# First attention chain rearranged: standardisation set on VectorE, MAX8 moved up, A + Aᵀ summed in PSUM, router gate after the first up product

## The chip, the cores and the metric

One core of one Trainium2 chip runs the whole program. The metric is device time in microseconds (us) of one execution. The engines are PE (TensorE, matrix products; PEld is its weight load), DVE (VectorE), ACT (ScalarE), POOL (GpSimd) and SP (SyncE, which issues DMAs). Each engine works through its own list of instructions in order and waits on semaphores.

## The reference

The inputs are four batches of 512 rows: `x` (512 wide) and `ctx_512` (128 wide). For each batch:

```python
Q = (ctx @ Wq.T) in 4 heads;  K = (ctx @ Wk.T) in 4 heads
sim = einsum('bhnd,bhmd->bnm', Q, K) / (sqrt(32) * 4)        # 512 x 512
threshold = the 153rd largest value of each row of sim
A = sigmoid(sim) * (sim >= threshold)
A = (A + A.T) * 0.5
x = x + (1 - gamma) * layernorm(x) + gamma * A                # gamma = sigmoid(gamma_raw)
z = layernorm(x)
scores = softmax(z @ gate_w.T)          # 8 experts, the best 2 of each row
y = sum over the chosen experts of weight * (silu(z @ w1[e]) * (z @ w3[e])) @ w2[e]
shared = (silu(z @ sw1) * (z @ sw3)) @ sw2                    # 704 wide
x = x + y + shared
```

## The kernel before

The program has three parts. An opening computes the attention of batch 0 up to its normed rows. A loop over the four batches then computes the shared expert of batch b while the attention of batch b + 1 runs beside it. Last comes a loop over 39 tiles of 128 (row, expert) pairs.

A tile is 128 of a batch's 512 rows; NT = 4. A batch's attention is this chain:

- PE: `turn_ctx` transposes the context, `query` and `similar` make the similarities in four PSUM banks (four products of 128 x 512 in float32).
- DVE: `sim_stats` takes mean and variance of each row. POOL: `standard` turns them, in seven small instructions, into a scale and a bias that standardise the row; five more make what `tanh` needs. ACT: `keep_sims` writes the four standardised tiles S.
- DVE and ACT: six rounds of halving find each row's threshold to within a few entries. DVE's `halve` counts tiles 0 and 1, ACT's `count` tiles 2 and 3, independently.
- DVE: `pick` marks the entries under the found bound, POOL: `put_entries` multiplies them by S, DVE: `pick_rank` works out which rank is wanted (seven groups of small instructions), takes the eight largest of each row (MAX8), chooses the threshold and passes a branch that redoes rows that were missed.
- ACT: `tanh` of S into A; POOL: `sigmoid` (one affine step); DVE: `mask` sets entries under the threshold to zero.
- PE: `turn_a` transposes A, 16 blocks of 128 x 128, into banks 0 to 3; POOL: `add_a` adds A to x; DVE: `join` adds the transposed banks to x and takes the row statistics.
- POOL: `normed` makes scale and bias and writes z tiles 0 and 1, ACT writes tiles 2 and 3. PE: `turn_z` transposes z; ACT and DVE split it in a high and a low half-precision part (`turn_z`, `low_z`).

The shared expert of a batch is six up products (`shared_up`, steps s = 0 to 5, each 24 products of 128 x 512 in half precision, the last one 12), each followed by `silu` on ACT and `hidden` on DVE, and then four down products (`shared_down`, steps 6 to 9). Product c + 2 waits for `hidden` of product c, since they share banks. `gate` makes the router's logits (48 narrow products).

The shared expert's weights are split in a high part (ACT, `high_shared`) and a low part (DVE, `low_shared`) after their norm is known (`gram_shared`, `sum_squares`, `cross_squares`, `spread_squares`, `norm`, `scale`). The squares of the routed experts' weights are summed on ACT (`square_expert`, 16 of them); SQUARES says at which step of batch 0 each of them stands.

The order on every engine is written out by hand. The pieces of the next batch's halving that run in the loop are placed by two tables: TAIL (rounds 0 to 3 of batch b + 2 beside the down products) and HEAD (rounds 4 and 5 of batch b + 1 beside up product 0: round 4 ahead of `silu` and `hidden`, round 5 behind them). Batch 1 has no tail before it, so its rounds 0 to 3 stand ahead of the loop.

## Time and profile before

| | us |
|---|---|
| median of 3 runs | 634.36 |
| lowest and highest of them | 633.35 and 636.12 |
| the profiled execution | 630.8 |
| its span, first to last instruction | 629.0 |
| PE busy in the span | 554.3 (88%) |
| DVE busy | 328.9 (52%) |
| POOL busy | 257.0 (41%) |
| ACT busy | 234.2 (37%) |

The profiled execution is 1.8 us longer than its span and 3.6 us shorter than the median. Busy shares are averages over three parts with different limits, so what an edit is worth has to be read in the stretch where it stands. In the profile's rows, a line such as L878 is a line of the kernel; names after it are the tile written and the tiles read. `room` holds S, A and z; `arena` holds x, zT and the split shared weights; `w_sb` holds the raw weights; `ps` is PSUM.

### The profile page before, as it was taken

Reading aid. Unit: us, or ns where it says so; the run is one execution under the profiler, and the core shown is the slowest. Engines: PE = TensorE matmul, PEld = TensorE weight load, DVE = VectorE, ACT = ScalarE, POOL = GpSimd, SP = SyncE. Lnnn points to the kernel's source line nnn. Section 1 sums busy time; section 2 is a strip of 40 time slices with the busy share of each in tenths; the row PEclk is TensorE's granted clock in tenths of the full one; section 3 lists DMA queues with packets and bytes.
Section 4 is the critical chain, followed back from the end, with each engine's and each line's share of the span. In section 5 each row is a group of like instructions: output and inputs, shape, how many; then the busy total and the mean of one; then the engine's idle time right before and its main releaser. Section 6 shows DMA issues by size and latency. Waiting matters only on the chain.

```text
span 629.0 us, 9449 instructions
## 1 busy us (share of the span) xinstructions
PE 554.3 (88%) x2707; PEld 304.7 (48%) x2708; DVE 328.9 (52%) x748; ACT 234.2 (37%) x478; POOL 257.0 (41%) x362
## 2 busy tenths in 40 slices
PE   6616777999879999999698999999999999999990
PEld 3604323444343544444353565666566556656650
DVE  2889878657876688569974122223222322222220
ACT  1798843695335743356302121112112211221110
POOL 2546234612484058315304244344444434443422
PEclk9956788999998999999699999999999999999996
DMA  8990200323001210140503444434434443444332
GB/s 285 367 392 6 85 0 5 135 83 134 1 1 67 94 42 0 68 159 1 183 2 133 143 76 78 81 67 77 82 74 69 81 84 67 72 79 83 52 50 33
DMA packets 31115, 56.45 MB, mean 90 GB/s; under 512 B 2280, under 2 KB 12776, under 8 KB 31088
## 3 DMA queue, kind: packets, MB, share of 16 engines
q0 software_dynamic: 8736, 20.45, 18.4%
q1 hardware_dynamic: 20240, 34.62, 15.4%
q10 hardware_dynamic: 2112, 1.05, 0.6%
q8 instruction: 13, 0.21, 0.1%
q14 instruction: 14, 0.11, 0.1%
HBM read 37.24 MB, written 18.87 MB: 89 GB/s over the span
## 4 chain that ended last, share of the span: by engine, by line
PE 63%; DVE 19%; issue 4%; DMA 3%; POOL 3%; ACT 3%; DVEq 0%; POOLq 0%; ACTq 0%
PE ps L1386 22%; PE ps L1403 15%; PE ps L1313 12%; PE ps L1302 5%; PE ps L1325 3%; DMA out<-room,ridx 2%; DVE junk L799 2%; PE ps L1395 2%; PE ps L1235 2%; DVE room L818 2%; DVE top L836 2%; DVE arena L950 1%; ACT room L602 1%; PE ps L1320 1%; DVE room L878 1%
## 5 line engine op out<-in xcount | busy, mean ns | idle before, releaser
L1386 PE MATMUL ps<-w_sb,room 128*128 x936 | 146.0, 312 | 2.7 <-DVE room L1088 2.7
L1302 PE MATMUL ps<-arena 128*128 128x512 f16 x528 | 122.0, 392 | 9.7 <-DVE arena L950 9.0
L1386 PEld LDWEIGHTS ps<-w_sb,room 128*128 128x128 f16 x936 | 91.2, 98 | 68.7 <-issue 24.6
L1403 PE MATMUL ps<-arena,room 128*128 (+1 forms) x234 | 106.8, 593 | 0.0
L715 ACT ACTIVATE room<-ps,scl 128x352 f32<-128x352 f32 x39 | 21.6, 555 | 212.3 <-PE ps L1386 212.3
L1183 DVE SCALAR_TENSOR_TENSOR room<-ps,scl,room 128x352 f32<-128x352 f32 x39 | 22.8, 584 | 132.4 <-ACT room L715 132.4
L1313 PE MATMUL ps<-sw_sb,arena 128*128 128x512 f32 x192 | 90.5, 615 | 0.0
L1302 PEld LDWEIGHTS ps<-arena 128*128 128x128 f16 x528 | 52.3, 100 | 75.6 <-DVE arena L950 11.4
L518 POOL DMA_INDIRECT out<-room,ridx x39 | 62.5, 1603 | 62.8 <-DVE room L1192 62.0
L505 POOL DMA_INDIRECT room<-z_rows,gidx x39 | 40.9, 1049 | 60.1 <-PE ps L1325 57.6
L1192 DVE TENSOR_SCALAR room<-ps,room 128x512 f32<-128x512 f32 x39 | 29.3, 751 | 66.3 <-PE ps L1403 60.4
L1403 PEld LDWEIGHTS ps<-arena,room 128*128 128x128 f32 (+1 forms) x234 | 41.6, 191 | 37.8 <-issue 37.8
L1313 PEld LDWEIGHTS ps<-sw_sb,arena 128*128 128x128 f32 x192 | 35.1, 194 | 49.4 <-issue 49.2
L419 POOL TENSOR_TENSOR room<-room 128x512 f32<-128x512 f32 x16 | 20.3, 1296 | 52.4 <-DVE room L818 52.4
L499 POOL COPY gidx<-tokid 128x1 int32 (+1 forms) x39 | 28.6, 734 | 21.5 <-DVE tokid L1080 21.0
L799 DVE TENSOR_SCALAR_CACHE_REDUCE junk<-room,tD 128x512 uint8<-128x512 f32 x48 | 33.8, 741 | 4.9 <-ACT room L574 4.4
L602 ACT ACTIVATE room<-room,tD 128x512 f32<-128x512 f32 x48 | 34.3, 716 | 0.7
L659 ACT ACTIVATE arena<-ps,scl 128x512 f32<-128x512 f32 (+1 forms) x24 | 16.4, 683 | 47.0 <-DVE arena L950 22.1
L430 POOL TENSOR_TENSOR w_sb<-w_sb 128x1408 f16<-128x1408 f32 x6 | 17.3, 2877 | 28.2 <-ACT w_sb L651 28.2
L513 POOL COPY ridx<-room 128x1 int32 (+1 forms) x39 | 7.1, 183 | 50.6 <-DMA out<-room,ridx 50.6
L1088 DVE TENSOR_TENSOR room<-ps,room 128x512 f16<-128x512 f32 x39 | 26.6, 681 | 0.1
L950 DVE SCALAR_TENSOR_TENSOR arena<-ps,scl,arena 128x512 f32<-128x512 f32 (+1 forms) x24 | 18.0, 749 | 16.2 <-ACT arena L659 16.0
(204 smaller groups left out, 712.3 us busy)
## 6 DMA issues: line engine op xcount, KB each, us to landing
w_sb<-in_L_ffn_w SPq DMA_DIRECT2D x16, 704.0 KB, 7.2
arena<-in_x SPq DMA_DIRECT2D x4, 1024.0 KB, 9.1
z_rows<-room SPq DMA_DIRECT2D x4, 1024.0 KB, 4.3
out<-arena SPq DMA_DIRECT2D x4, 1024.0 KB, 4.5
arena<-in_L_ffn_w SPq DMA_DIRECT2D x8, 512.0 KB, 5.2
w_sb<-in_L_ffn_sw SPq DMA_DIRECT2D x2, 1408.0 KB, 9.0
arena<-in_L_ffn_w SPq DMA_DIRECT2D x8, 192.0 KB, 5.7
sw_sb<-in_L_ffn_sw SPq DMA_DIRECT2D x1, 1280.0 KB, 16.1
```

Of the source, the lines that this page charges most:

```text
L499: gp.tensor_copy(gidx[par][:], tokid[:, bass.ds(j, 1)]).then_inc(sm("gidx_made"), 1)
L505: gp.indirect_dma_start(out=zg[par], out_offset=None, in_=z_dram[:], in_offset=bass.IndirectOffsetOnAxis(ap=gidx[par][:], axis=0)).then_in ...
L518: gp.indirect_dma_start(out=out[:], out_offset=bass.IndirectOffsetOnAxis(ap=ridx[:], axis=0), in_=ysb[par], in_offset=None, compute_op=ALU ...
L602: act_follow(act.activation(count_junk[t - at[0]], S[:, t, :], ACT.Sign, bias=tD[:, t:t + 1], scale=-1.0, accum_out=cnt[:, t:t + 1]))
L799: follow(dve.tensor_scalar(junk[:, t, :], S[:, t, :], tD[:, t:t + 1], None, ALU.is_ge, ALU.add, accum_out=cnt[:, t:t + 1]))
L950: dve.scalar_tensor_tensor(hgs[P - m:P, c, :], bank(gate_at)[P - m:P], scl[P - m:P, 0, 1:2], silu_part[P - m:P], ALU.mult, ALU.mult).then_ ...
L1088: dve.tensor_tensor(zgT[par][:, 1], bank(EZ).rearrange("p (k n) -> p k n", k=KC), zgT[par][:, 0], ALU.subtract).then_inc(sm("zgT_done"), 1)
L1192: dve.tensor_scalar(ysb[par], bank(EY + par), weight, None, ALU.mult).then_inc(sm("y_done"), 1)
L1302: ins = pe.matmul(bank(HG0 + 2 * (c % 2) + a), w, zT[b % 2][:, hz, k, :], start=(k == 0 and hw == hz), stop=(k == KC - 1 and hw == 1))
L1313: ins = pe.matmul(bank(HG0 + t), hgs[P - m:P, c, t * P:(t + 1) * P], sw2_sb[P - m:P, c, :], start=(c == 0), stop=(c == SC - 1))
L1386: ins = pe.matmul(bank(EH + 2 * par + a)[:, 0:FI], zgT[par][:, hz, k, :], w13_v[:, bass.ds(e + E * a, 1), k, hw, :].rearrange("p a i -> p ...
L1403: ins = pe.matmul(bank(EY + par), hgT[par][0:m, c, :], w2_v[0:m, bass.ds(e, 1), c, :].rearrange("p a n -> p (a n)"), start=(c == 0), stop= ...
```

## The change

The edits concern batch 0's attention, and batch 1's where it overlaps batch 0.

- Standardisation of batches 0 and 1: DVE does the arithmetic (`standard_spread`, `standard_set`), POOL does the power in between (`root`) and the five instructions for tanh behind it (`standard_tail`).
- Batch 0's S: DVE's new `keep_sims` writes tiles 0 and 1, ACT writes tiles 2 and 3.
- `stats1(0)`, the statistics of x, moves from ahead of batch 0's halving into its rounds 0 and 1; `scale(0)` moves from behind round 5 to behind `mask(0)`.
- `pick_rank(0)` takes its four MAX8 ahead of its small instructions.
- `add_a(0)` on POOL is gone. `turn_a(0)` adds A itself to the banks: 16 products of 128 x 128 against the identity where transposes stood, and four products of 128 x 512 with the identity. They are plain accumulating products.
- `similar(1)` stands ahead of `turn_a(0)`, not behind it. The squares' sum uses other banks (NORM, CROSS).
- `normed(0)` on POOL subtracts the mean and multiplies by the root; DVE makes ACT's bias, behind a wait for the root.
- Up product 0 of batch 0 waits only for two of batch 1's sim banks to be read, and takes the high parts first. `gate(0)` and `logits(0)` come behind it.
- Batch 1: rounds 0 to 2 ahead of the loop, rounds 3 to 5 behind `silu` and `hidden` of product 0.
- Of the 16 squares, 4 stand ahead of `high_shared` (9 stood behind it), 12 at steps 1 to 6.

```diff
-        NORM = 7
+        NORM, CROSS = 6, 1
+        DVE_SIMS = (0, 1)
...
-        HEAD = (4, 5)
+        FRONT = (0, 1, 2)
+        HEAD = ([], [4], [4], [4])
+        REST = ([3, 4, 5], [5], [5], [5])
...
-        EARLY_SQUARES = 9
-        SQUARES = [None] * EARLY_SQUARES + [(0, s) for s in (4, 5, 5, 5, 6, 6, 6)]
+        EARLY_SQUARES = 4
+        SQUARES = [None] * EARLY_SQUARES + [(0, s) for s in (1, 2, 2, 3, 3, 4, 4, 4, 5, 6, 6, 6)]
...
+            def standard_spread(b):
+                dve.wait_ge(sm("stats3"), NT * (b + 1))
+                if b:
+                    dve.wait_ge(sm("tanh_set"), b)
+                link(dve.tensor_tensor(sc3[:, 5, :], mv3[:, :, 0], mv3[:, :, 0], ALU.mult))
+                link(dve.tensor_scalar(sc3[:, 6, :], sc3[:, 5, :], 1e-10, 1e-37, ALU.mult, ALU.add))
+                dve.scalar_tensor_tensor(sc3[:, 4, :], mv3[:, :, 1], SPREAD ** -2, sc3[:, 6, :], ALU.mult, ALU.add).then_inc(sm("spread_set"), 1)
+
+            def standard_set(b):
+                RS, BIAS = 0, 1
+                dve.wait_ge(sm("root_set"), b + 1)
+                link(dve.scalar_tensor_tensor(sc3[:, 5, :], sc3[:, RS, :], -1.0, mv3[:, :, 0], ALU.mult, ALU.mult))
+                dve.tensor_scalar(sc3[:, BIAS, :], sc3[:, 5, :], SHIFT, None, ALU.add).then_inc(sm("standard_set"), 1)
+
+            def keep_sims():
+                dve.wait_ge(sm("standard_set"), 1)
+                for t in DVE_SIMS:
+                    dve.tensor_scalar(S[:, t, :], bank(sim_bank(0, t)), sc3[:, 0, t:t + 1], sc3[:, 1, t:t + 1],
+                                      ALU.mult, ALU.add).then_inc(sm("sim_done"), 1)
...
             sim_stats(0)
+            standard_spread(0)
             set_gamma()
-            stats1(0)
+            standard_set(0)
+            keep_sims()
             start_halving(0)
             for i in range(HALVINGS):
                 halve(0, i)
-                if i == 2:
+                if i < 2:
+                    stats1(0, range(2 * i, 2 * i + 2))
+                if i == 3:
                     sum_squares(0)
-                if i == 3:
-                    spread_squares(0)
-                if i == 5:
-                    scale(0)
             pick(0)
+            spread_squares(0)
             pick_rank(0)
             mask(0)
+            scale(0)
             join(0)
             sim_stats(1)
-            dve.wait_ge(sm("norm_set"), 1)
+            standard_spread(1)
             low_gate()
+            standard_set(1)
             low_shared(0)
+            low_z(0)
             low_shared(1)
-            low_z(0)
-            logits(0)
             start_halving(1)
-            for i in range(HEAD[0]):
+            for i in FRONT:
                 halve(1, i)
...
+                if b == 0:
+                    dve.wait_ge(sm("rows_root"), 1)
+                    dve.scalar_tensor_tensor(sc2[:, 2, :], sc2[:, 1, :], -1.0, mv2[:, :, 0], ALU.mult, ALU.mult).then_inc(sm("norm_set"), 1)
...
+                    if b == 0:
+
+                        if j < NT - 1:
+                            pe.matmul(bank(j), ident[:], A[:, j, :], start=True, stop=False)
+                            for i in range(j):
+                                pe.matmul(bank(j)[:, i * P:(i + 1) * P], A[:, i, j * P:(j + 1) * P], ident[:], start=False, stop=False)
+                        for t in range(j + 1):
+                            last = j == NT - 1
+                            if last and t == j:
+                                pe.matmul(bank(j), ident[:], A[:, j, :], start=True, stop=False)
+                                for i in range(j):
+                                    pe.matmul(bank(j)[:, i * P:(i + 1) * P], A[:, i, j * P:(j + 1) * P], ident[:], start=False, stop=False)
+                            ins = pe.matmul(bank(t)[:, j * P:(j + 1) * P], A[:, j, t * P:(t + 1) * P], ident[:], start=False, stop=last)
...
+                if (b, c) == (0, 0):
+                    pe.wait_ge(sm("sim_done"), NT + 2)
+                    for hw, hz in ((0, 0), (1, 0), (0, 1)):
+                        if hw:
+                            pe.wait_ge(sm("sw_low"), 3)
...
-            cross_squares(0)
             turn_ctx(1)
+            cross_squares(0)
             query(1)
+            similar(1)
             turn_a(0)
-            similar(1)
             turn_z(0)
-            pe.wait_ge(sm("sw_low"), 1)
-            gate(0)
```

Three places show how instructions move. The first is PE's list between the shared weights' norm and the transposes of z, before the change; L1251 is `cross_squares`, L1228 `query`, L1259 `turn_a`, L1235 `similar`, L1275 `turn_z`.

```order
L1251 MATMUL ps<-wnorm,arena 128x1
L1221 MATMUL ps<-ident,room 128x128 x4
L1228 MATMUL ps<-room,qk 128x512
L1259 MATMUL ps<-ident,room 128x128 x16
L1235 MATMUL ps<-room 128x512 x4
L1275 MATMUL ps<-ident,room 128x128 x16
```

This is the same place after the change, as far as the third tile of A; L1296 is `similar(1)`, L1322, L1324 and L1331 are `turn_a(0)`.

```order
L1282 MATMUL ps<-ident,room 128x128 x4
L1312 MATMUL ps<-wnorm,arena 128x1
L1289 MATMUL ps<-room,qk 128x512
L1296 MATMUL ps<-room 128x512 x4
L1322 MATMUL ps<-room,ident 128x512
L1331 MATMUL ps<-ident,room 128x128
L1322 MATMUL ps<-room,ident 128x512
L1324 MATMUL ps<-ident,room 128x128
L1331 MATMUL ps<-ident,room 128x128 x2
L1322 MATMUL ps<-room,ident 128x512
L1324 MATMUL ps<-ident,room 128x128 x2
L1331 MATMUL ps<-ident,room 128x128 x6
```

`similar(1)` has moved ahead of `turn_a(0)`, and four products of 128 x 512 stand among the blocks.

The second place is DVE's list from `pick(0)` to the MAX8 of `pick_rank(0)`, before the change (L818 and L817 are `pick`, L836 the MAX8).

```order
L818 TENSOR_SCALAR room,cnt<-room,thr 128x512 x2
L817 TENSOR_SCALAR thr<-tD 128x2
L818 TENSOR_SCALAR room,cnt<-room,thr 128x512 x2
L824 TENSOR_SCALAR okc<-cnt 128x4
L825 TENSOR_TENSOR oh<-iota_e,okc 128x32
L827 TENSOR_REDUCE arena<-oh 128x1
L829 TENSOR_SCALAR arena<-arena 128x1
L830 STREAM_TRANSPOSE arena<-arena 128x32
L831 TENSOR_REDUCE arena<-arena 128x1
L833 COPY arena<-arena 1x1 x4
L836 MAX top<-room 128x8 x4
```

After the change the same stretch on DVE reads as follows (L863 is `pick`, L960 `spread_squares(0)`, L871 the MAX8).

```order
L863 TENSOR_SCALAR room,cnt<-room,thr 128x512 x2
L960 COPY wnorm<-ps 128x1
L871 MAX top<-room 128x8 x4
L876 TENSOR_SCALAR okc<-cnt 128x4
L877 TENSOR_TENSOR oh<-iota_e,okc 128x32
L879 TENSOR_REDUCE arena<-oh 128x1
L881 TENSOR_SCALAR arena<-arena 128x1
L882 STREAM_TRANSPOSE arena<-arena 128x32
L883 TENSOR_REDUCE arena<-arena 128x1
L885 COPY arena<-arena 1x1 x4
```

The MAX8 follow `pick` at once, and the small instructions come behind them.

The third place is DVE's list around `hidden(0, 0)` (L950), before the change; L926 is a `low_shared`, L799 to L804 a round of batch 1's halving.

```order
L926 SCALAR_TENSOR_TENSOR arena<-w_sb,scl,arena 128x4x128 x2
L799 TENSOR_SCALAR junk,cnt<-room,tD 128x512 x2
L803 TENSOR_SCALAR okc<-cnt 128x2
L804 SCALAR_TENSOR_TENSOR tD<-okc,tD 128x2
L950 SCALAR_TENSOR_TENSOR arena<-ps,scl,arena 128x512
L799 TENSOR_SCALAR junk,cnt<-room,tD 128x512 x2
```

After the change the same place on DVE reads as follows; L1007 is `hidden(0, 0)`, L998 `logits(0)`.

```order
L983 SCALAR_TENSOR_TENSOR arena<-w_sb,scl,arena 128x4x128 x2
L1007 SCALAR_TENSOR_TENSOR arena<-ps,scl,arena 128x512
L998 TENSOR_SCALAR lg<-ps,scl 128x32
L844 TENSOR_SCALAR junk,cnt<-room,tD 128x512 x2
L848 TENSOR_SCALAR okc<-cnt 128x2
L849 SCALAR_TENSOR_TENSOR tD<-okc,tD 128x2
```

Two rounds have moved from ahead of `hidden(0, 0)` to behind it, and `logits(0)` with them.

## Rows read from the trace of the kernel before

**Rows 1.** The page: span, and the shares of the chain that ended last.

```profile
span 629.0 us, 9449 instructions
...
PE 63%; DVE 19%; issue 4%; DMA 3%; POOL 3%; ACT 3%; DVEq 0%; POOLq 0%; ACTq 0%
```

**Rows 2.** Stretches: length, busy us of PE, PEld, DVE, ACT, POOL, clock, DMA.

```profile
69.20:109.20 40.00, 32.27 (x120) 12.78 (x120) 34.15 (x88) 20.36 (x52) 12.02 (x14) 0.86 0.00 1
109.20:148.70 39.50, 39.47 (x180) 19.30 (x180) 22.56 (x57) 29.99 (x63) 14.53 (x26) 1.00 0.33 116
```

**Rows 3.** Timeline of the opening up to batch 0's counts (start, us, engine, line).

```profile
16.89 1.06 POOL L406 TENSOR_TENSOR sc<-sc,mhalf 128x4 f32<-128x4 f32 x1
...
18.61 0.78 ACT L574 ACTIVATE room<-ps,sc 128x512 f32<-128x512 f32 x1 [9.04 <-POOL sc L408]
...
21.43 0.75 DVE L799 TENSOR_SCALAR_CACHE_REDUCE junk<-room,tD 128x512 uint8<-128x512 f32 x1 [1.62 <-ACT room L574]
...
35.70 0.56 ACT L552 COPY room<-ps 128x512 f32<-128x512 f32 x1
```

**Rows 4.** Groups by line and shape, 0 to 130 us: the statistics of x.

```profile
L781 DVE BATCH_NORM_STATS2 st<-arena 128x6 f32<-128x512 f32 x8 | 5.3, 666 | 0.6 <-DMA arena<-in_x 0.6
```

**Rows 5.** Timeline of batch 0 from `pick` to the row statistics.

```profile
36.06 4.96 POOL L419 TENSOR_TENSOR room<-room 128x512 f32<-128x512 f32 x4 [4.94 <-DVE room L818]
...
38.85 0.97 DVE L824 TENSOR_SCALAR okc<-cnt 128x4 f32<-128x4 f32 x1
...
42.67 2.47 DVE L836 MAX8 top<-room 128x8 f32<-128x512 f32 x4
...
47.22 4.78 DVE L878 SCALAR_TENSOR_TENSOR room<-room,thr 128x512 f32<-128x512 f32 x4 [1.27 <-POOL room L425]
...
48.06 6.32 POOL L436 TENSOR_TENSOR arena<-arena,room 128x512 f32<-128x512 f32 x4 [0.70 <-DVE room L878]
...
52.05 1.11 PE L1259 MATMUL ps<-ident,room 128*128 128x128 f32 x4 [0.57 <-DVE room L878]
...
58.18 0.18 DVE L888 BATCH_NORM_AGGREGATE mv<-st 128x2 f32<-128x6 f32 x1
```

**Rows 6.** Timeline of PE: float32 products, transposes of z, up products.

```profile
14.51 9.76 PE L1246 MATMUL ps<-w_sb 128*128 128x128 f32 x86
...
52.96 5.53 PE L1235 MATMUL ps<-room 128*128 128x512 f32 x8
...
61.45 1.94 PE L1275 MATMUL ps<-ident,room 128*128 128x128 f32 x16 [2.96 <-POOL room L461]
...
67.30 1.42 PE L1284 MATMUL ps<-gw,arena 128*128 128x8 f16 x48 [3.91 <-DVE arena L937]
...
69.18 12.86 PE L1302 MATMUL ps<-arena 128*128 128x512 f16 x48 [0.45 <-ACT room L574]
...
120.33 3.70 PE L1235 MATMUL ps<-room 128*128 128x512 f32 x8
```

**Rows 7.** Stretches of one microsecond; the number before the last two is the granted clock.

```profile
67.00:68.00 1.00, 0.70 (x27) 0.73 (x28) 0.16 (x1) 1.00 (x3) 0.55 (x3) 0.54 0.12 35
...
73.00:74.00 1.00, 1.00 (x4) 0.43 (x3) 1.00 (x3) 0.90 (x5) 0.00 (x0) 0.54 0.00 0
```

**Rows 8.** Timeline of DVE in batch 1's attention, beside batch 0's up products.

```profile
93.26 0.15 DVE L824 TENSOR_SCALAR okc<-cnt 128x4 f32<-128x4 f32 x1
...
95.25 2.47 DVE L836 MAX8 top<-room 128x8 f32<-128x512 f32 x4
...
104.93 2.71 DVE L878 SCALAR_TENSOR_TENSOR room<-room,thr 128x512 f32<-128x512 f32 x4
...
108.34 0.74 DVE L950 SCALAR_TENSOR_TENSOR arena<-ps,scl,arena 128x512 f32<-128x512 f32 x1
```

**Rows 9.** DVE's waits, 55 to 109.2 us: line, releaser, us in total, times, longest.

```profile
DVE arena L950 <- ACT arena L659: 3.5, 1, 3.5
DVE lg L941 <- PE ps L1284: 1.6, 1, 1.6
```

More of the change, by code:

```diff
@@ L467, in low_experts @@
                         low_expert(g)
-            standard(0)
+            gp.wait_ge(sm("spread_set"), 1)
+            root(0)
+            standard_tail(0)
             blend(0)
+            put_entries(0)
             norm(0)
-            put_entries(0)
             sigmoid(0)
-            add_a(0)
             normed(0)
-            standard(1)
+            gp.wait_ge(sm("spread_set"), 2)
+            root(1)
+            standard_tail(1)
             for b in range(B):
@@ L568, in keep_sims @@
             def keep_sims(b):
-                for t in range(NT):
+                for t in range(len(DVE_SIMS) if b == 0 else 0, NT):
                     act.wait_ge(sm("sim_made"), NT * b + t + 1)
@@ L674, in _ @@
                 square_expert(n)
+            high_shared()
             normed(0)
@@ L685, in _ @@
                     if s == 0 and b + 1 < B:
-                        count(b + 1, HEAD[0])
+                        for i in HEAD[b]:
+                            count(b + 1, i)
                     if s < SC:
@@ L694, in _ @@
                         if s == 0:
-                            count(b + 1, HEAD[1])
+                            for i in REST[b]:
+                                count(b + 1, i)
                         if s == 1:
@@ L776, in _, with stats1 @@
             follow(dve.memset(missed, 0.0))
-            def stats1(b):
+            def stats1(b, tiles=range(NT)):
                 dve.wait_ge(sm(f"x_in{b % 2}"), 16 * (b // 2 + 1))
-                for t in range(NT):
+                for t in tiles:
                     link(dve.bn_stats(st1[:, t, :], x1[b % 2][:, t, :]))
@@ L1127, in _ @@
                         if s == 0 and b + 1 < B:
-                            halve(b + 1, HEAD[0])
+                            for i in HEAD[b]:
+                                halve(b + 1, i)
                         hidden(b, s)
+                        if (b, s) == (0, 0):
+                            logits(0)
                     else:
@@ L1250, in cross_squares @@
                 pe.wait_ge(sm("squares_summed"), which + 1)
-                pe.matmul(bank(NORM)[:, 0:1], ones, wnorm[:, which, 0:1], start=True, stop=True).then_inc(sm("squares_crossed"), 1)
+                pe.matmul(bank(CROSS)[:, 0:1], ones, wnorm[:, which, 0:1], start=True, stop=True).then_inc(sm("squares_crossed"), 1)
             def turn_a(b):
@@ L1293, in shared_up @@
                     pe.wait_ge(sm("y_added"), NT * b)
+                if (b, c) == (0, 0):
[3 more added lines that the diff above has]
+                            pe.wait_ge(sm("sw_low"), 3)
+                        for k in range(KC):
+                            if hz:
+                                pe.wait_ge(sm("zT_done"), k + 1)
+                            elif not hw:
+                                pe.wait_ge(sm("zT_high"), k + 1)
+                            for a in range(2):
+                                ins = pe.matmul(bank(HG0 + a), sw13_v[:, a, k, hw, 0:P], zT[0][:, hz, k, :],
+                                                start=(k == 0 and hw == hz), stop=(k == KC - 1 and hz == 1))
+                    ins.then_inc(sm("s_up"), 1)
+                    return
                 if b == 0:
@@ L1350, in _ @@
                         shared_up(b, s)
+                        if (b, s) == (0, 0):
+                            gate(0)
                         if s == SC - 1 and b + 2 < B:
```

68 lines of the change are left out of this document (44 added, 24 removed).

## Prediction

> **What bounds the kernel now.** I read the page first. The span is 629.0 us, and the chain that ended last lies on PE for 63% of it and on DVE for 19% [rows 1]. The change touches only the opening and batch 0's up products, so I went on to the busy time by stretch. From 69.2 to 109.2 us DVE works 34.15 of 40.00 us and PE runs at a mean granted clock of 0.86; from 109.2 to 148.7 us PE works 39.47 of 39.50 us [rows 2]. So there are two stretches that the change can shorten: the opening, a chain that passes from engine to engine, and the up products of batch 0, which are paced by DVE's list. The marker that I forecast is the end of `hidden(0, 3)` at 109.08 us (L950, 108.34 + 0.74) [rows 8]. Behind it PE is full and its work is the same, so what that marker gains or loses is carried on to the end.
>
> DVE's list is in order, so I split the way to the marker at the end of batch 0's row statistics, 58.36 us (L888) [rows 5]. From there to the marker is 50.72 us. In it DVE idles 3.5 us ahead of `hidden(0, 0)`, waiting for `silu`, and 1.6 us ahead of `logits(0)` [rows 9].
>
> **The change, part by part.**
>
> *Until the halving.* Before, S waits for POOL's chain, and ACT then writes four tiles at 0.78 us; DVE starts to count at 21.43 us [rows 3]. Now the power (1.06 us) stays on POOL, five DVE instructions at about 0.2 us stand for six POOL ones at about 0.3, and ACT and DVE write two tiles each. That saves two tiles, 1.4 us, and some 0.5 us of the chain: the count starts about 1.9 us earlier, near 19.5 us. DVE's way of doing a tile from PSUM is not in the trace as such; the nearest row is L950, one pass over 512 columns from PSUM, 0.74 us [rows 8], and I take that.
>
> *During the halving.* The statistics of x used to run while DVE waited for S. They now stand in rounds 0 and 1: 4 x (0.67 + 0.18) = 3.4 us [rows 4, 5]. `scale(0)` leaves the list: five instructions like the 0.15 us L824, about 0.2 with their hand-over, 1.0 us [rows 8]. On DVE: -1.9 + 3.4 - 1.0 = +0.5, less 0.2 for the copy of `spread_squares` that goes behind `pick`: `pick` is 0.3 us later, not earlier. ACT's rounds end 1.9 us earlier, at 33.8 instead of 35.70 [rows 3], but DVE is what `pick` waits for. So the first edit by itself gives nothing: the cover of the statistics has been taken away. Bounds: 0.5 us earlier to 0.8 us later.
>
> *From pick to the masks.* `pick` ends about 39.2 us. POOL's `put_entries` takes 4.96 us and ends at 41.02 [rows 5], now 41.3. Before, DVE's small instructions filled that time, slowly (the first took 0.97 us against 0.15 in batch 1, where POOL was idle [rows 5, 8]), and the MAX8 came at 42.67. Now three MAX8 run beside POOL and the fourth ends at 41.3 + 0.7 = 42.0, 3.1 us earlier than 45.14. Behind them come the small instructions, undisturbed 95.25 - 93.26 = 1.99 us [rows 8], and from the MAX8's end to the first mask the old 47.22 - 45.14 = 2.08 us with the branch [rows 5]. Masks start at 42.0 + 2.0 + 2.1 = 46.1 us, 1.1 us earlier. Without `add_a` beside them the four masks should take the 2.71 us of batch 1, not 4.78 [rows 5, 8]. The last mask ends at 48.8 us, 3.2 us earlier than 52.00.
>
> What speaks against the move is POOL's `sigmoid`, which now runs beside the small instructions. The row says that a DVE instruction beside POOL can grow by 0.8 us (0.97 against 0.15); two of them would cost 1.6 us. The Trainium skill, "SBUF — State Buffer", "Who interferes with whom", says that a DVE instruction with two SBUF inputs contends with a GpSimd instruction that reads SBUF, that whoever issues first holds the shared ports for its whole instruction, and that one with a single SBUF input (outside the two-port modes) does not contend. By it the masks gain their 2.07 us, the MAX8 run free beside `put_entries`, and `oh8` (L825, L838 before) may each wait for one `sigmoid` instruction; the trace agrees for the masks. No row shows a MAX8 beside POOL.
>
> *The sum A + Aᵀ on PE.* This is the price of losing `add_a`. A plain float32 product takes two passes: 86 passes of 128 columns in 9.76 us for 43 products, 0.113 us a pass, and 8 of 512 columns in 3.70 us for four [rows 6], both at the full clock. `turn_a(0)` is then 3.70 + 32 x 0.113 = 7.3 us instead of 16 one-pass transposes, of which only the last four, 1.11 us, stood behind the last mask [rows 5]. PE starts behind the first mask, 46.9 us, has work without a gap and ends at 54.2; the last `join` ends at about 55.0 and the row statistics 0.2 us earlier than before, at 58.2. So PE gives back 3.0 of the 3.2 us. At half the clock these products take twice as long, 14.6 us; that is the first rival.
>
> *From the row statistics to the marker.* What goes are the two idles, 3.5 + 1.6 = 5.1 us [rows 9]. What comes: a wait for POOL's root in `join(0)`, about 1.5 us (one small instruction, a power of 1.06 as in L406 [rows 3], hand-over), with `sim_stats(1)` queued behind it; a wait for POOL's power in `standard_set(1)`, 1.2 us less the 0.3 of `low_gate` that stands in it, with `low_shared` and `low_z` queued behind; six small instructions, 1.2 us; and a rest of the wait for `silu(0, 0)`, 0.5 us, since ACT now has three rounds ahead of it instead of five (a round is (35.70 - 21.43) / 6 = 2.4 us [rows 3]). That is 4.1 to 4.4 us; I take 4.4. The stretch gets 0.7 us shorter. `silu(0, 0)` and up product 0 come 3 to 5 us earlier, but the three rounds that were ahead of `hidden(0, 0)` are now behind it, on the same DVE list; that is why almost nothing of this reaches `hidden(0, 3)`. Bounds: 0.7 us longer (the waits full, one contended instruction more) to 5.1 us shorter (no new wait counts).
>
> *The squares.* Five more squares stand beside the up products. ACT works 20.36 of 40.00 us there [rows 2], and each `silu` has slack while DVE is late; nothing. If one delays `silu(0, 2)` it costs up to 1.5 us.
>
> **Sum.** -0.2 - 0.7 = -0.9 us: span 628.1, and with the 1.8 us around it 629.9 for the profiled execution. That one lies 3.6 us under the median of the runs; carried over to the median, 634.36 - 0.9 = 633.5 us. About 0.5%, 3.2 us, is what a measurement of this kernel can tell from no change, so I expect no difference to be seen.
>
> **The rivals.**
>
> 1. *The clock falls ahead of `turn_a(0)` (slower).* PE idles between `similar(1)` and the first mask. ACT's `keep_ctx(1)` is now at 33.8 us; with its 0.56, the query's two passes at half the clock (4 x 0.46 us), `keep_query` like `keep_ctx` and the hand-overs `similar(1)` starts about 37.2 us and needs the 5.53 us of L1235, part of it at the lower level [rows 6]: it ends at 42.7 to 44, and the gap is 2.9 to 4.2 us. In the trace a gap of 2.96 us was followed by transposes at the full level (16 in 1.94 us), and in the gap of 3.91 us ahead of `gate(0)` the clock fell: 0.54 in the microsecond at 67 [rows 6, 7]. Ours lies between. If it falls to 1.2 GHz and comes back as fast as behind 69.18, where the steady work had run 4.7 us when it rose at about 73.9 [rows 6, 7], 2.35 us are lost and the sum is +1.5: 635.9 us. If it stays down through all 14.6 us, +6.4: 640.8 us. It decides as soon as more than 1.8 us of `turn_a(0)` run at half the clock. For it: the gap's length. Against it: `similar(1)` has just raised the clock.
> 2. *The rounds moved behind `hidden(0, 0)` are hidden after all (faster).* If DVE's new waits fall into time that it would have lost anyway, all 5.1 us come out: 634.36 - 0.2 - 5.1 = 629.1 us. For it: `hidden(0, 0)` itself comes some 4 us earlier. Against it: 34.15 of 40.00 us busy.
> 3. *The shared ports.* Two instructions of `pick_rank(0)` each wait for a POOL instruction, +1.6 us on the masks' start; PE passes it on in full: 633.5 + 1.6 = 635.1 us. By the page named above this is to be expected of the two with two SBUF inputs; the rows show the wait beside POOL's TENSOR_TENSOR only.
> 4. *A late `silu`*, as above: 634.9 us.
>
> **How the numbers follow.** Forecast 0.45, clock 0.25 (0.06 of it at the long end), hidden after all 0.18, ports 0.07, late `silu` 0.05. The likeliest is 633.5 us, by itself 631.5 to 635. Faster by over 0.5% (under 631.2) is rival 2 and 0.06 of the forecast's low edge: 0.24. Slower by over 0.5% (over 637.5) is the long end of rival 1 and the edges of rivals 1 and 3: 0.12. The rest, 0.64, lies within. The range reaches from between rival 2 and the forecast, 630.0, to just over the short end of rival 1, 637.0.
>
> **What would show it right or wrong.** Right: the first MAX8 starts before 40 us and the first mask near 46; the masks take about 2.7 us; `turn_a(0)` takes about 7 us at a granted clock of 1.00; the row statistics end near 58 us; up product 0 starts some 2 us earlier and `hidden(0, 0)` some 4 to 5; `hidden(0, 3)` ends near 108 us. The prediction is wrong if the clock reads 0.50 at 47 us, if `pick` starts before 34.5 us, or if `hidden(0, 3)` ends before 105 us.

## The result, and the profile after

| | before | after |
|---|---|---|
| median (13 runs each), us | 634.33 | 637.71 |
| lowest and highest | 633.25 and 636.12 | 634.38 and 639.4 |
| the profiled execution | 630.8 | 637.77 |
| its span | 629.0 | 635.3 |

The ratio is 1.0041 (95% interval 1.0025 to 1.0056): the change makes the kernel 3.4 us slower. I had forecast 633.5 us, 0.9 us faster, with a range up to 637.0. The time lies above that range, and the change went the other way.

The two traces differ by 6.3 us and the medians by 3.4. The trace of before was of an execution 3.6 us under its median; what was different in it comes out in the experiments. First the page of the changed kernel, its span and the shares of the chain that ended last (against [rows 1]):

```profile
span 635.3 us, 9483 instructions
...
PE 63%; DVE 20%; issue 5%; POOL 5%; DMA 3%; ACT 2%; DVEq 0%; POOLq 0%; ACTq 0%
```

POOL has 5% of the chain where it had 3%. The timeline of DVE, from the first count to the wait behind the row statistics (against [rows 3, 5]):

```profile
20.10 0.75 DVE L844 TENSOR_SCALAR_CACHE_REDUCE junk<-room,tD 128x512 uint8<-128x512 f32 x1
...
35.61 0.74 DVE L863 TENSOR_SCALAR_CACHE_REDUCE room<-room,thr 128x512 f32<-128x512 f32 x1
...
39.19 1.87 DVE L871 MAX8 top<-room 128x8 f32<-128x512 f32 x3
41.44 0.69 DVE L871 MAX8 top<-room 128x8 f32<-128x512 f32 x1 [0.38 <-POOL room L431]
42.05 0.68 DVE L876 TENSOR_SCALAR okc<-cnt 128x4 f32<-128x4 f32 x1
42.77 0.73 DVE L877 TENSOR_TENSOR oh<-iota_e,okc 128x32 f32<-128x32 f32 x1
...
47.15 2.74 DVE L929 SCALAR_TENSOR_TENSOR room<-room,thr 128x512 f32<-128x512 f32 x4 [1.27 <-issue]
...
56.96 0.69 DVE L938 TENSOR_TENSOR arena<-ps,arena 128x512 f32<-128x512 f32 x1 [0.26 <-PE ps L1331]
...
60.67 0.18 DVE L942 BATCH_NORM_AGGREGATE mv<-st 128x2 f32<-128x6 f32 x1
62.33 0.16 DVE L945 SCALAR_TENSOR_TENSOR sc<-sc,mv 128x4 f32<-128x4 f32 x1 [1.48 <-POOL sc L468]
```

Up to the MAX8 the forecast holds: `pick` ends near 39.2 us and three MAX8 run beside POOL's `put_entries` at 0.62 us each, as fast as with POOL idle in the kernel before (four in 2.47 us [rows 5]). Then two small instructions take 0.68 and 0.73 us. The masks start at 47.15 us, not at 46.1, and take 2.74 us as forecast. From there the row statistics need 13.7 us where 12.1 was forecast (46.1 to 58.2), and end at 60.85 instead of 58.36. The timeline of PE shows why:

```profile
37.73 5.51 PE L1296 MATMUL ps<-room 128*128 128x512 f32 x8 [0.68 <-ACT room L579]
47.96 1.84 PE L1322 MATMUL ps<-room,ident 128*128 128x512 f32 x2 [4.72 <-DVE room L929]
...
64.63 3.94 PE L1352 MATMUL ps<-ident,room 128*128 128x128 f32 x16 [7.71 <-POOL room L472]
71.42 2.09 PE L1383 MATMUL ps<-arena 128*128 128x512 f16 x6 [2.85 <-ACT room L597]
```

and the stretches of one microsecond around it, with the granted clock ahead of the last two numbers (1.00 is 2.4 GHz, 0.50 is 1.2 GHz):

```profile
47.00:48.00 1.00, 0.04 (x1) 0.04 (x1) 0.85 (x2) 0.91 (x3) 0.00 (x0) 1.00 0.11 39
48.00:49.00 1.00, 1.00 (x2) 0.51 (x3) 1.00 (x2) 1.00 (x2) 0.00 (x0) 0.62 0.00 1
49.00:50.00 1.00, 1.00 (x3) 0.48 (x3) 0.96 (x4) 0.03 (x1) 0.00 (x0) 0.50 0.00 0
50.00:51.00 1.00, 1.00 (x4) 0.48 (x3) 0.61 (x4) 0.25 (x1) 0.00 (x0) 0.50 0.00 0
51.00:52.00 1.00, 1.00 (x5) 0.52 (x4) 0.00 (x0) 1.00 (x1) 0.00 (x0) 0.68 0.00 0
52.00:53.00 1.00, 1.00 (x7) 0.74 (x6) 0.00 (x0) 1.00 (x1) 0.00 (x0) 1.00 0.00 0
```

`similar(1)` ends at 43.24 us (37.73 + 5.51), PE idles 4.72 us, starts the sum, and within a microsecond it runs at 1.2 GHz, until about 51.6 us. That is the first rival. The third thing is on POOL, in its timeline from `put_entries` to the z tiles:

```profile
36.45 4.96 POOL L431 TENSOR_TENSOR room<-room 128x512 f32<-128x512 f32 x4 [3.43 <-DVE room L863]
...
41.93 3.03 POOL L437 TENSOR_SCALAR room<-room,gam 128x512 f32<-128x512 f32 x4
...
62.40 4.15 POOL L472 TENSOR_SCALAR room<-arena,mv,sc 128x512 f32<-128x512 f32 x2
```

against the z tiles in the trace of before:

```profile
60.54 1.53 POOL L461 TENSOR_SCALAR room<-arena,sc 128x512 f32<-128x512 f32 x2
```

The `sigmoid` (L437) runs from 41.93 us, right beside the two slow small instructions, and the two z tiles, now as subtract and multiply, take 2.08 us each instead of 0.77. `turn_z(0)`, which waits for the first of them, starts at 64.63 (61.45 before) and takes 3.94 us instead of 1.94 [rows 6]. Beside the up products DVE is fuller than before, 36.23 of 40.23 us against 34.15 of 40.00, by the view of stretches (against [rows 2]):

```profile
71.42:111.65 40.23, 31.00 (x168) 13.57 (x168) 36.23 (x92) 28.57 (x63) 11.95 (x14) 0.87 0.00 1
```

The marker `hidden(0, 3)` ends at 111.65 us (109.08 before, [rows 8]). Behind it ACT has three squares in a row, which I had costed at nothing. ACT's timeline:

```profile
112.34 1.36 ACT L654 ACTIVATE arena<-w_sb 128x1408 f32<-128x1408 f32 x1
...
113.88 1.38 ACT L654 ACTIVATE arena<-w_sb 128x1408 f32<-128x1408 f32 x1
...
115.45 1.38 ACT L654 ACTIVATE arena<-w_sb 128x1408 f32<-128x1408 f32 x1
...
118.48 0.68 ACT L682 ACTIVATE arena<-ps,scl 64x512 f32<-64x512 f32 x1 [1.09 <-PE ps L1394]
```

and in the same place the clock falls once more, by the stretches:

```profile
112.00:114.00 2.00, 2.00 (x16) 2.00 (x15) 0.75 (x1) 1.91 (x4) 2.00 (x3) 0.77 0.75 199
114.00:116.00 2.00, 2.00 (x9) 1.29 (x8) 0.00 (x0) 1.91 (x3) 2.00 (x4) 0.50 1.07 398
```

Batch 0's first down product comes 4.25 us later than in the first trace, at 119.14 us against 114.89, of which 2.57 stood at the marker.

**My theory, with the sizes that the runs below gave:** the sum on PE (dearer than the `add_a` that it replaces, and at half the clock), POOL's subtract form, and ACT's squares (or the clock in the same place) cost 2.4, 1.3 and 0.9 us; the rest of the change saves about 1 us. **The rivals:** order at the port that POOL and DVE share, in batches 1 and 2; or the loss sits in `similar(1)`, moved away from `turn_z(0)`.

### The profile page after: what moved, and what is told of

The parts are those of the page before. It is cut to its first block, busy times and chain, and to the rows that moved or that the text cites. A ratio compares the mean times of both kernels' runs of the same rounds, so it can differ in the third digit from the quotient of the medians.

```text
span 635.3 us, 9483 instructions
## 1 busy us (share of the span) xinstructions
PE 560.9 (88%) x2731; PEld 309.2 (49%) x2732; DVE 333.8 (53%) x761; ACT 232.6 (37%) x476; POOL 246.6 (39%) x344
## 3 DMA queue, kind: packets, MB, share of 16 engines
q10 hardware_dynamic: 2112, 1.05, 0.6%
## 4 chain that ended last, share of the span: by engine, by line
PE 63%; DVE 20%; issue 5%; POOL 5%; DMA 3%; ACT 2%; DVEq 0%; POOLq 0%; ACTq 0%
PE ps L1476 22%; PE ps L1493 15%; PE ps L1405 9%; PE ps L1394 3%; DVE junk L844 3%; PE ps L1417 3%; PE ps L1296 2%; PE ps L1485 2%; DVE st L806 2%; DVE arena L1007 1%; PE ps L1352 1%; DMA out<-room,ridx 1%; DVE top L871 1%; DVE room L863 1%; POOL arena L448 1%
## 5 line engine op out<-in xcount | busy, mean ns | idle before, releaser
L1394 PE MATMUL ps<-arena 128*128 128x512 f16 x504 | 114.8, 388 | 11.0 <-DVE arena L1007 11.0
L1394 PEld LDWEIGHTS ps<-arena 128*128 128x128 f16 x504 | 49.8, 100 | 72.4 <-DVE arena L1007 13.0
L988 DVE SCALAR_TENSOR_TENSOR w_sb<-w_sb,scl 128x1408 f16<-128x1408 f32 x10 | 24.3, 2426 | 5.6 <-ACT w_sb L674 5.6
L1007 DVE SCALAR_TENSOR_TENSOR arena<-ps,scl,arena 128x512 f32<-128x512 f32 (+1 forms) x24 | 18.0, 749 | 16.4 <-ACT arena L682 16.1
```

What stands on the lines that cost most here:

```text
L1007: dve.scalar_tensor_tensor(hgs[P - m:P, c, :], bank(gate_at)[P - m:P], scl[P - m:P, 0, 1:2], silu_part[P - m:P], ALU.mult, ALU.mult).then_ ...
L1394: ins = pe.matmul(bank(HG0 + 2 * (c % 2) + a), w, zT[b % 2][:, hz, k, :], start=(k == 0 and hw == hz), stop=(k == KC - 1 and hw == 1))
```

## The experiments

The table splits each kernel's trace by its timeline rows: start of the first mask; from there to POOL's first instruction behind batch 0's row statistics; from there to the start of `hidden(0, 3)`; from there to the first down product of batch 0; from there to the start of the last `turn_z`. My forecast in the same form stands below it. Medians are of all runs of a kernel, ratios against runs of before on the same chip.

| kernel | first mask | to row statistics | to hidden(0,3) | to down product | to last turn_z | median | ratio, 95% interval |
|---|---|---|---|---|---|---|---|
| before | 47.22 | 11.24 | 49.88 | 6.55 | 146.03 | 634.33 | |
| ctl_before | 47.90 | 11.23 | 49.98 | 6.55 | 148.85 | one run, 634.49 | |
| after | 47.15 | 13.79 | 49.97 | 8.23 | 148.95 | 637.71 | 1.0041, 1.0025 to 1.0056 |
| ctl_after | 46.59 | 13.52 | 49.96 | 8.23 | 148.04 | 637.23 | 1.0051, 1.0032 to 1.0069 |
| warm_a | 46.87 | 12.10 | 49.95 | 7.49 | 148.02 | 636.21 | 1.0035, 1.0024 to 1.0047 |
| no_sum | 47.41 | 11.40 | 49.99 | 8.21 | 148.56 | 634.89 | 1.0011, 0.9994 to 1.0027 |
| z_affine | 47.06 | 13.77 | 48.62 | 7.49 | 148.47 | 635.7 | 1.0027, 1.0013 to 1.0042 |
| combo | 46.74 | 11.39 | 48.64 | 8.22 | 148.89 | 633.41 | 0.998, 0.9964 to 0.9996 |
| squares | 47.37 | 13.77 | 49.96 | 6.55 | 148.04 | 637.1 | 1.003, 1.0012 to 1.0049 |
| max8_only | 46.41 | 11.38 | 49.85 | 8.23 | 148.80 | 634.3 | 1.0006, 0.9987 to 1.0026 |
| port | 47.57 | 13.77 | 49.97 | 7.50 | 145.96 | 635.17 | 1.0, 0.9982 to 1.0018 |
| port_before | 48.06 | 11.24 | 49.97 | 6.55 | 147.05 | 632.42 | 0.998, 0.9958 to 1.0002 |
| best1 | 47.20 | 11.39 | 48.64 | 6.56 | 145.74 | 629.7 | 0.9943, 0.992 to 0.9966 |
| best2 | 47.41 | 11.40 | 47.99 | 6.55 | 146.77 | 630.3 | 0.9947, 0.9924 to 0.9969 |
| forecast | 46.1 | 12.2 | 49.2 | 6.55 | as before | 633.5 | |

### The changed kernel and the kernel before, once more

No edit in either.

> The changed kernel once more, unedited: a second trace of it. Theory 1 (the kernel is slower by what the opening lost and by TensorE's clock at turn_a(1), the same in every execution): 637.7 us, the clock at 0.50 in turn_a(0), row statistics at 60.9, marker hidden(0,3) at 111.6, product 5 of batch 0 at half clock again. Rival, the order at the shared port: the low_expert of VectorE beside add_a of GpSimd takes 4.63 and 6.17 us in one execution and 2.5 in another, by chance; then this trace has other durations there and the runs spread over some 5 us.

> The kernel before once more, unedited, for a second trace. Theory (the kernel before lets VectorE's low_expert in behind GpSimd's first add_a tile, the changed kernel only behind the fourth, in every execution): the third low_expert of batches 1 and 2 takes 2.45 and 2.5 us again, where five kernels with the change took 4.6 (once 3.2) and 6.17. Rival (chance): one of them takes over 4 us. The one profiled execution of before (630.8) lies under all its timed runs (632.8 to 636.5); by the rival that is because both instructions were lucky there.

Measured: the changed kernel gave 637.23 us, with the same second, third and fourth intervals as the first trace to 0.3 us. So the loss in the opening is there in both traces, and again in those of z_affine, squares and port, which leave the sum as it is (13.77 us each). The kernel before gave 634.49 us, and here I was wrong: its third `low_expert` took 4.67 us in batch 1 and 6.17 us in batch 2, as in the kernels with the change. The timelines of DVE and POOL in batch 2, first of the new trace of before:

```profile
249.41 4.92 POOL L436 TENSOR_TENSOR arena<-arena,room 128x512 f32<-128x512 f32 x4
...
249.65 6.17 DVE L931 SCALAR_TENSOR_TENSOR w_sb<-w_sb,scl 128x1408 f16<-128x1408 f32 x1 [0.81 <-ACT w_sb L651]
```

then of the trace that the prediction was made from:

```profile
247.53 6.33 POOL L436 TENSOR_TENSOR arena<-arena,room 128x512 f32<-128x512 f32 x4
...
247.77 2.51 DVE L931 SCALAR_TENSOR_TENSOR w_sb<-w_sb,scl 128x1408 f16<-128x1408 f32 x1 [0.81 <-ACT w_sb L651]
```

The same instructions, 0.24 us apart in both. Once DVE comes in behind POOL's first tile, once behind the fourth. This, 2.8 us in the last interval of the table (146.03 against 148.85), is most of what set the profiled execution of before under its median. It belongs to both kernels, so it is no cause of the difference between their medians.

### The clock ahead of the sum

```diff
             similar(1)
+            for i in range(5):
+                pe.matmul(bank(3), qT[:, 0:P], cT, start=True, stop=True)
             turn_a(0)
```

> Five extra products of 512 columns between similar(1) and turn_a(0), into a bank that is written afresh afterwards; their result is never read. Theory 1, part clock: TensorE is kept at work from 43.2 to 47.9 us, the granted clock stays 1.00 in turn_a(0), which takes 7.3 us instead of 9.0, and the row statistics end near 59 us instead of 60.85; some 1.8 us off the end, 635.9. Rival (the loss is GpSimd's z in the subtract form and VectorE's joins, not TensorE): the row statistics move by under 0.5 us and the time stays at 637.7. Second rival: the clock falls all the same, since the extra products end ahead of the first mask; no change.

Measured: 636.21 us, 1.0 to 1.5 us less than the two medians of the unedited changed kernel. That is about the spread of the runs, so the size is read from the trace. The clock stays up, by the stretches of this kernel:

```profile
47.00:49.00 2.00, 1.44 (x6) 0.85 (x6) 2.00 (x4) 1.66 (x4) 0.00 (x0) 1.00 0.04 15
49.00:51.00 2.00, 2.00 (x11) 1.28 (x10) 1.29 (x6) 0.53 (x1) 0.00 (x0) 1.00 0.00 0
```

and the way from the first mask to the row statistics is 12.10 us, within 0.1 of what the forecast had for the full clock. So the half clock costs 1.4 to 1.7 us there (13.52 and 13.79 against 12.10), and even without it the sum on PE is 0.9 us longer than the way by POOL (11.24).

### The sum back on POOL

```diff
             sigmoid(0)
+            add_a(0)
             normed(0)
...
-                    if b == 0:
-
-                        if j < NT - 1:
-                            pe.matmul(bank(j), ident[:], A[:, j, :], start=True, stop=False)
...
-                        continue
```

> The sum A + A^T goes back to GpSimd (its add_a(0) after the sigmoid), turn_a(0) is again 16 transposes. Theory 1, part sum: the row statistics end near 58.3 us as before instead of 60.85 (the half clock then costs 16 instructions only), and the time falls by 2.5 us to 635.2. Rival (add_a on GpSimd collides with pick_rank's small instructions and masks, as the sigmoid did, and gives it back): the masks end 1 to 2 us later, row statistics at 60 or above, the time stays within 1 us of 637.7.

Measured: 634.89 us, 2.3 to 2.8 us less than the changed kernel, and 11.40 us from mask to row statistics. The sum is the largest part of the loss. The clock is still at 0.50 from 49 us on in this kernel, as it is in the trace of before from 46 to 56 us, and it costs little here: with 16 transposes no wait for PE shows ahead of the joins. It is the 20 two-pass products that make the half clock dear.

### POOL's z tiles in the old form

```diff
-                if b == 0:
-                    for t in POOL_ROWS:
-                        gp.tensor_scalar(z[:, t, :], x1[0][:, t, :], mv2[:, t, 0:1], sc2[:, 1, t:t + 1],
-                                         ALU.subtract, ALU.mult).then_inc(sm("z_done"), 1)
-                    return
```

> GpSimd's two z tiles of batch 0 in the old form (multiply and add with the two per-row numbers that VectorE's last instruction of the join makes), the rest as in the changed kernel. Theory (the subtract form is what takes 2.08 us a tile): the tiles take 0.77 us each, the last z tile comes 2.6 us earlier on GpSimd, turn_z(0) ends 1.5 to 2 us earlier, and the time falls to 636.2. Rival (the 2.08 us are contention with the instruction beside it): the tiles take 2 us in the old form too, no change.

Measured: 635.7 us, 1.5 to 2.0 us less, at the edge of the spread; the trace is plainer. The group of the z tiles on POOL, 34 to 69 us (busy and mean ns, then idle), of this kernel:

```profile
L475 POOL TENSOR_SCALAR room<-arena,sc 128x512 f32<-128x512 f32 x2 | 1.5, 768 | 0.4 <-DVE sc L940 0.4
```

and of the changed kernel:

```profile
L472 POOL TENSOR_SCALAR room<-arena,mv,sc 128x512 f32<-128x512 f32 x2 | 4.2, 2084 | 0.1
```

768 against 2084 ns a tile, at the price of waiting 0.4 us for DVE's instruction. The way to `hidden(0, 3)` falls by 1.35 us, from 49.97 to 48.62. Whether the operations or the two source tiles of the scalars make the form slow was not separated.

### Both together

The two edits above in one kernel.

> The changed kernel with the sum back on GpSimd (no_sum) and GpSimd's z tiles in the multiply and add form (z_affine) together. Theory (two separate costs on one chain, 2.4 and 1.6 us): they add up, marker hidden(0,3) ends near 107.9 us and the time is 633.4, as before the change. Rival (they hide each other: with the sum on GpSimd its z tiles start later or VectorE paces): 634.5 to 635.

Measured: 633.41 us, as expected, and 0.9964 to 0.9996 of before, so 0.3 to 2.3 us faster. The costs are separate and add up. What is left of the change (MAX8 moved up, the standardisation on DVE, the gate behind the first up product) is worth about 1 us, although it still carries the squares.

### The squares

```diff
-        SQUARES = [None] * EARLY_SQUARES + [(0, s) for s in (1, 2, 2, 3, 3, 4, 4, 4, 5, 6, 6, 6)]
+        SQUARES = [None] * EARLY_SQUARES + [(0, s) for s in (1, 2, 2, 3, 3, 4, 5, 5, 5, 6, 6, 6)]
```

> The changed kernel with two of ScalarE's three expert squares of step 4 of batch 0 moved back to step 5. Theory (they stand ahead of keep_ctx and silu(0,5) and make the first shared down product 0.9 us late): hidden(0,5) follows hidden(0,3) by 6.6 us as before instead of 7.2 to 8.3, and the time falls by 0.6 to 0.9 us to 636.8. Rival (down products wait for something else, or step 5's squares now hold up the normed tiles): 637.5, no change.

Measured: the way from the marker to the first down product is 6.55 us, as in the kernel before. ACT's timeline of this kernel in that place:

```profile
112.52 1.37 ACT L654 ACTIVATE arena<-w_sb 128x1408 f32<-128x1408 f32 x1
...
113.88 0.57 ACT L575 COPY room<-ps 128x512 f32<-128x512 f32 x1
...
116.99 0.68 ACT L682 ACTIVATE arena<-ps,scl 64x512 f32<-64x512 f32 x1 [2.54 <-PE ps L1394]
```

`keep_ctx` (L575) follows one square, not three. Against the kernels with the full clock there and the squares unmoved (7.49, 7.49 and 7.50) it is 0.94 us. The time, 637.1, is only 0.1 to 0.6 us under the changed kernel, which the spread of the runs (634.38 to 639.19) does not tell from none or from 0.9: the trace shows the term, the times do not settle its size.

### MAX8 moved up, alone

The kernel before, with `tops()` ahead of the small instructions in `pick_rank(0)` and nothing else of the change.

```diff
+                def tops():
...
+                if b == 0:
+                    tops()
                 dve.wait_ge(sm("under_end"), NT * (b + 1))
...
-                for t in range(NT):
-                    dve.wait_ge(sm("entries_put"), NT * b + t + 1)
-                    dve.max(top8[:, t, :], A[:, t, :]).then_inc(sm("top_done"), 1)
+                if b:
+                    tops()
```

> The kernel before with one part of the change alone: MAX8 of batch 0 ahead of pick_rank's small instructions. The prediction's step (MAX8 runs freely beside GpSimd, the small instructions and the masks come 1.1 us earlier): MAX8 0.62 to 0.69 us a tile beside put_entries, first mask near 46.2 us, row statistics near 57.3, time 633.3. Rival (the small instructions now meet GpSimd's sigmoid at the shared port, 0.7 us each instead of 0.15): first mask at 46.9 or later, time within 0.5 us of 634.3.

Measured: 634.3 us, no difference from before (0.9987 to 1.0026). The timelines of DVE, POOL and ACT:

```profile
42.37 0.15 DVE L831 TENSOR_SCALAR okc<-cnt 128x4 f32<-128x4 f32 x1
42.55 0.19 DVE L832 TENSOR_TENSOR oh<-iota_e,okc 128x32 f32<-128x32 f32 x1
...
46.41 4.93 DVE L884 SCALAR_TENSOR_TENSOR room<-room,thr 128x512 f32<-128x512 f32 x4 [1.27 <-POOL room L425]
...
43.75 3.01 POOL L425 TENSOR_SCALAR room<-room,gam 128x512 f32<-128x512 f32 x4 [2.03 <-ACT room L584]
...
42.83 2.93 ACT L584 ACTIVATE room<-room,sc 128x512 f32<-128x512 f32 x4
```

and ACT's `tanh` in the changed kernel:

```profile
39.91 3.08 ACT L607 ACTIVATE room<-room,sc 128x512 f32<-128x512 f32 x4 [2.23 <-DVE top L871]
```

The masks start 0.8 and 1.5 us earlier than in the two traces of before. The two small instructions take 0.15 and 0.19 us, since here the `sigmoid` starts only at 43.75 us. It waits there for ACT's `tanh`, which stands behind `high_shared` (42.83 us); the change put `high_shared` behind `tanh` (39.91 us), and that brought the `sigmoid` beside the small instructions. From the start of `pick` to the first mask it is 10.5 us here (35.93 to 46.41), 12.0 in both traces of before and 11.5 in both of the changed kernel, a measure that the chance in the first microseconds does not touch. The forecast, 35.5 to 46.1, is 10.6. So the step itself does what I forecast. Why the time does not follow stays open: this trace has the half clock at `turn_a(1)` (0.50 from 110 to 113 us), and the way from the marker to the down product is 8.23 us instead of 6.55, which eats the gain; but one trace does not speak for twelve runs, and the interval holds a gain of 0.8 us.

### The order at the port

```diff
                     gp.wait_ge(sm("blended"), NT * b + t + 1)
+                    if b >= 2 and t == 1:
+                        gp.wait_ge(sm("w_low"), 3 * (b - 1))
                     gp.tensor_tensor(x1[b % 2][:, t, :], x1[b % 2][:, t, :], A[:, t, :], ALU.add).then_inc(sm("a_added"), 1)
```

> The changed kernel, with GpSimd's second add_a tile of batches 2 and 3 waiting for VectorE's low_expert of that round, so that VectorE goes first. Theory (the order at the port costs 1.6 us in batch 1 and 1.7 us in batch 2): low_expert takes at most 2.5 us in both, the last turn_z comes 1.7 to 3.3 us earlier, and the time falls to 635 (3.3 us if both count, 1.7 if batch 1's is hidden behind the shared products). Rival (VectorE's time is given back, since add_a's last tiles come later and the joins wait for them): under 0.7 us.

> The kernel before with the one edit of the run named port: GpSimd's second add_a tile of batches 2 and 3 waits for VectorE's low_expert. Theory (the loss at the port is in both kernels, and has nothing to do with the change; the first trace of before was an execution without it): low_expert 1.7 to 2.5 us in both batches and 2.2 us off the time, 632.1, the same gain as on the changed kernel (637.4 to 635.2). Rival (before mostly runs in the good order by itself): under 0.7 us, 633.7 or more.

Measured: 635.17 us on the changed kernel, 2.1 to 2.5 us less; 632.42 on the kernel before, 1.5 us less than the unedited one beside it (633.87), a ratio of 0.998 with an interval that just reaches 1. The timelines of DVE and POOL in batch 2, changed kernel with this edit:

```profile
251.18 1.26 POOL L450 TENSOR_TENSOR arena<-arena,room 128x512 f32<-128x512 f32 x1
...
251.41 2.51 DVE L990 SCALAR_TENSOR_TENSOR w_sb<-w_sb,scl 128x1408 f16<-128x1408 f32 x1 [0.81 <-ACT w_sb L676]
...
254.09 2.49 POOL L450 TENSOR_TENSOR arena<-arena,room 128x512 f32<-128x512 f32 x2 [1.65 <-DVE w_sb L990]
```

One wait on POOL gives the order that was luck in the first trace of before. On the way to the last `turn_z` it saves 2.1 to 3.0 us of the changed kernel's trace (145.96 against 148.04 and 148.95) and 1.8 of the other's (147.05 against 148.85). The two gains do not differ by more than the spread. The rival falls as an explanation of the change and stands as a cost of both.

### A faster version, and similar(1) put back

best1 is the changed kernel with the edits of no_sum, z_affine, port and squares; best2 has in addition

```diff
-            similar(1)
             turn_a(0)
+            similar(1)
```

> The changed kernel with four edits together: the sum on GpSimd, z tiles in the multiply and add form, add_a's second tile behind low_expert (port) and ScalarE's squares as in the run squares. Theory (four separate costs: 633.4 for the first two, 2.2 for the port, 0.4 for the squares): 630.8, some 0.55% under the kernel before. Rival (the port's gain is hidden once the opening is shorter): 632.5 or more.

> As best1, with TensorE's similar(1) behind turn_a(0) again, as in the kernel before. Theory (similar(1) keeps the granted clock at 1.00 for turn_z(0), which then takes 1.95 us instead of 3.65, and it costs nothing, since TensorE is idle between turn_a(0) and turn_z(0)): up product 0 starts 0.5 to 1.7 us earlier than in best1 and the time is 629.5. Rival (similar(1) is then later than VectorE wants its statistics, or VectorE's low parts pace up product 0): no change, 630.8, or up to 1 us slower.

Measured: best1 629.7 us, 0.9943 of before and so 0.3 to 0.8% faster. Against port_before, which has the same wait at the port, it is 2.7 us less (629.7 against 632.42): by the medians, that is what the rest of the change is worth with the sum and the z tiles put back and the squares moved. best2 630.3 us. `turn_z(0)` in best1:

```profile
61.24 3.65 PE L1331 MATMUL ps<-ident,room 128*128 128x128 f32 x16 [8.11 <-POOL room L477]
```

and in best2:

```profile
61.47 2.83 PE L1331 MATMUL ps<-ident,room 128*128 128x128 f32 x16 [3.55 <-POOL room L477]
```

It takes 2.83 us instead of 3.65 and `hidden(0, 3)` comes 0.65 us nearer, but the times do not differ. In the second trace of before, with `similar(1)` in that place, `turn_z(0)` took 3.36 us. So the last rival is worth 0.65 us in the trace, and nothing that the times can tell.

## Why the prediction was wrong

**The step that failed** is "*the sum A + Aᵀ on PE*": "`turn_a(0)` is then ... 7.3 us" at the full clock. The rival that I gave 0.25, the clock falling ahead of it, is what happened, at its short end: I had 2.35 us lost, and it is 1.4 to 1.7 (13.52 and 13.79 against 12.10). I took the gap as 2.9 to 4.2 us and it was 4.72, since the masks came 1.05 us later than forecast. So the sum cost 2.4 us where I had 0.96. `turn_a(0)` took 8.96 and 8.70 us in the two traces, and 7.27 in warm_a, where the clock stayed up: the products were counted rightly, the clock was not. That is 1.5 of the 4.2 us between 633.5 and 637.7, and by itself would have made 635.0. The rest lies at two places that I put at nothing: POOL's z tiles, 1.35 us, of which waits that I had taken too dear give 0.6 back, and the way behind the marker, 1.7 us in both traces, where the clock was at half (0.94 by three squares where it stayed up). My sign for the clock was 0.50 at 47 us; it read 0.50 from 49 us.

Point by point, for the changed kernel:

- *Until the halving, pick:* the count starts 1.3 us earlier (20.10 against 21.43), and `pick` 0.4 us later than before (35.23). Forecast 1.9 and 0.3: the start came 0.6 short, and `pick` was right, with nothing to show for the edit.
- *MAX8:* right; they run freely beside `put_entries`.
- *The small instructions:* rival 3 took part. Beside the `sigmoid` two of them took 1.41 us (0.68 + 0.73), against 0.34 us when the `sigmoid` started later (max8_only): 1.07 us. With it the masks start only 0.07 and 0.63 us earlier than in the trace that I read, not 1.1. I had named the `sigmoid` as what speaks against the move and gave it 0.07; what I had not read is that `tanh`, now ahead of `high_shared`, brings it forward. One of the two, L876, has one SBUF input. By the Trainium skill, "SBUF — State Buffer", "Who interferes with whom", such an instruction contends only in its two-port modes; no run here shows in which mode it ran.
- *The masks:* 2.74 us, right.
- *The sum on PE:* +2.3 to 2.6 us on the row statistics, where I had +0.96. Put back, it gives 2.3 to 2.8 us.
- *From the row statistics to the marker:* forecast -0.7, measured 0.0. Without the subtract form it is 48.62 against 49.88, so -1.3: the waits were together costed 0.6 us too dear, and the z tiles, which I took as unchanged, cost 1.35 (49.97 against 48.62). `turn_z(0)`, also taken as unchanged, took 3.94 and 3.83 us in the two traces; with `similar(1)` directly ahead of it, it took 1.94 and 3.36 in the two of before. `hidden(0, 0)` came 3.8 us nearer to the row statistics (21.07 us behind them, 24.83 before), and the rounds behind it took most of that up again, as forecast; the rival by which 5.1 us come out did not happen. Two rounds moved there, not the three that the prediction speaks of.
- *The squares:* forecast nothing, measured +0.94 in the traces with the full clock there. With the half clock the last `silu` waits for PE instead (1.09 us in ACT's rows above), and the two losses overlap: 8.23 in all. I had asked whether a square delays a `silu` of the up products while DVE is late. The place was behind the marker, where DVE is not late any more and `keep_ctx` and the last `silu` stand behind them. In max8_only the half clock alone, without the three squares, gives the same 8.23; so in the two traces of the changed kernel, both at half clock, the squares add nothing on top.
- *Behind the marker nothing changes:* wrong by the squares, and by the clock at `turn_a(1)`. It was at half there in four of the seven traces with the three squares in a row and in one of the seven others. What decides it I did not find: PE's idle time ahead of it, 2.0 us, is the same in the changed kernel, where it fell, and in before and warm_a, where it did not.

The sum of the terms, means of the two traces of the changed kernel against ctl_before: first mask -1.0, row statistics +2.4, marker 0.0, down product +1.7, last `turn_z` -0.35: +2.7 us, of 3.4 measured (one or two traces of a kernel, with chance in the first and last columns).

**What was wrong in the reading:** I worked from one execution that lay 3.6 us under its median, and carried its sum over unasked. Its 2.8 us at the port did not spoil this forecast, since they belong to both kernels, but they would have been the better change.

## What to carry to other kernels

Ask of each moved piece of work not only how long it takes, but what its new engine did just before: a move that freed the masks of 2 us came back as 20 two-pass products behind an idle PE. Read an operation in the form that it will have; the same 128x512 pass on POOL cost 768 ns in one form and 2084 in the other. And when the profiled execution lies well off the median, look for the instruction that makes it so before costing anything else; here one wait beside that instruction was worth 2.1 to 2.5 us on the changed kernel and 1.5 on the one before.

## What the runs showed of the hardware that I had not expected

- A POOL TENSOR_SCALAR over 128x512 float32 took 2084 ns as subtract and multiply with scalars from two tiles, and 768 ns as multiply and add with scalars from one.
- A DVE instruction with two SBUF inputs that comes 0.24 us after the first of four POOL TENSOR_TENSOR can get in behind the first of them (2.51 us in all) or only behind the fourth (6.17 us), with the same instructions and the same distance. The second is the usual case: in all nine other traces that lack the wait of the run port it took 6.16 or 6.17 us in batch 2. What decides it was not found.
- PE, after 4.72 us of idling, was at 1.2 GHz within a microsecond of its next work and back at 2.4 GHz 3.7 us after that work began; five products in that gap kept it at 2.4 GHz.
- MAX8 over 128x512 ran at 0.62 us beside POOL's TENSOR_TENSOR (three in 1.87 us), as without it (four in 2.47 us).
